# A two-layer graph network on one core: the feed-forward residual added by identity products on TensorE, and three steps moved in their engines' order

### Which function is being tuned?

```python
h    = elu(gat_heads(x, adj, W_heads, a_heads))      # 4 heads, 256 wide each
out  = elu(gat_heads(h, adj, W_out, a_out))          # one head, 256 wide
ffn  = maximum(out @ w1 + b1, 0) @ w2 + b2
y    = ffn + out                                     # the residual of the change
x    = layernorm(x + layernorm(y) * gamma + beta)
q, k, v = x @ Wq.T + bq, x @ Wk.T + bk, x @ Wv.T + bv   # 8 heads, 32 wide each
att  = softmax(mask(q k.T / sqrt(32))) @ v
x    = layernorm(x + att @ Wo.T + bo)
```

### Which lines change?

The four transposes, ScalarE's copy and GpSimd's two sums go. The feed-forward product stays open in PSUM, and each 128x128 block of the ELU output is added to it by two more products, the high and the low half of `gat2_g` as weights and an identity of type fp32r as the moving operand. VectorE adds `b2_r` itself. The high half (ScalarE) and the low half (VectorE) of `gat2_g` are no longer made at the end of the iteration that makes `gat2_g`, but at the start of the next: the high half behind the two `slope` copies, the low half between the two pairs of leaky and maximum steps. On ScalarE the scaling of the output moves from ahead of the x1 copy to behind the ELU exponential `gat_e` of graph 0.

```diff
@@ PRODUCTS
-    ("ffn1", "b4", "D", "hid_high"), ("wh2_0", "b5", "B", "wh2_ready_0"), ("h_t", "b7", "D", "h_t_ready"),
+    ("ffn1", "b4", "D", "hid_high"), ("wh2_0", "b5", "B", "wh2_ready_0"),
@@ build
+        ident_r = sb("ident_r", [P, P], F32R)
-        h_res = sb("h_res", [P, G, F])
@@ tensor engine
-            def split_product(dst, lhs, rhs):
+            def split_product(dst, lhs, rhs, last=True):
...
-                                       stop=(k == n - 1 and i == 2))
+                                       stop=(last and k == n - 1 and i == 2), skip_group_check=not last)
...
-                    pe.wait_ge(*read("h_t", it))
-                    ps = at("h_t")
-                    pe.wait_ge(dve_done["gat2_ready"], n_d)
-                    for b in range(G):
-                        for oc in range(KC):
-                            c = b * F + oc * P
-                            mm = pe.transpose(ps[:, c:c + P], gat2_g[:, oc, b, :], ident[:])
-                    mm.then_inc(pe_done["h_t_done"], 1)
-
                     pe.wait_ge(*read("ffn2", it))
                     ps = at("ffn2")
                     pe.wait_ge(dve_done["hid_low"], n_d)
                     for b in range(G):
                         mm = split_product(ps[:, b * F:(b + 1) * F], chunks(hid_p, lambda t, k: t[:, k, b, :]),
-                                           chunks(w2_w, lambda t, k: t[:, k, :]))
+                                           chunks(w2_w, lambda t, k: t[:, k, :]), last=False)
+                        for oc in range(KC):
+                            for i, part in enumerate(gat2_gp):
+                                mm = pe.matmul(ps[:, b * F + oc * P:b * F + (oc + 1) * P], part[:, oc, b, :], ident_r[:],
+                                               start=False, stop=(i == 1), skip_group_check=True)
                     mm.then_inc(pe_done["ffn2_done"], 1)
@@ scalar engine, behind the two slope copies
+                if D:
+                    act.wait_ge(dve_done["gat2_ready"], n_d)
+                    act.activation(gat2_gp[0][:], gat2_g, ACT.Copy).then_inc(act_done["gat2_high"], 1)
...
-                if D:
-                    act.wait_ge(pe_done["h_t_done"], n_d)
-                    act.activation(h_res[:].rearrange("p b n -> p (b n)"), at("h_t")[:], ACT.Copy)\
-                        .then_inc(act_done["h_t_ready"], 1)
...
@@ scalar engine: these three move from behind the output scaling to ahead of it
+                if D:
+                    act.wait_ge(pe_done["x1_t_done"], n_d)
+                    act.activation(x1_t[0][:].rearrange("p k b n -> p (k b n)"), at("x1_t")[:], ACT.Copy)\
+                        .then_inc(act_done["x1_t_high"], 1)
+                if B:
+                    act.wait_ge(pe_done["add2_scores_done"], n_b)
+                    for b in range(G):
+                        a = act.activation(add2_z[:, b], at("add2_scores")[:, b * P:(b + 1) * P], ACT.Identity,
+                                           bias=wh2[:, b, F:F + 1])
+                    a.then_inc(act_done["add2_sum_f"], 1)
+                if A:
+                    act.wait_ge(pe_done["gat_done_0"], n_a)
+                    act.activation(gat_e[:, 0, :], at("gat_0")[:], ACT.Exp, bias=-1.0).then_inc(act_done["gat_exp_0"], 1)
                 if E:
...
@@ scalar engine, end of the iteration
-                if B:
-                    act.wait_ge(dve_done["gat2_ready"], n_b)
-                    act.activation(gat2_gp[0][:], gat2_g, ACT.Copy).then_inc(act_done["gat2_high"], 1)
@@ gpsimd
-                    pool.wait_ge(act_done["h_t_ready"], n_d)
-                    for b in range(G):
-                        p = pool.tensor_tensor(h_res[:, b], h_res[:, b], b2_r[:], ALU.add)
-                    p.then_inc(pool_done["h_ready"], 1)
@@ vector engine, start of the iteration
                 if A:
-                    for hp in range(HA // 2):
...
+                    leaky_max(0)
+                if D:
+                    dve.wait_ge(act_done["gat2_high"], n_d)
+                    dve.tensor_tensor(flat(gat2_gp[1][:], "k b n"), flat(gat2_g, "k b n"),
+                                      flat(gat2_gp[0][:], "k b n").bitcast(F32), ALU.subtract).then_inc(dve_done["gat2_low"], 1)
+                if A:
+                    leaky_max(1)
...
-                    dve.wait_ge(pool_done["h_ready"], n_d)
-                    dve.tensor_tensor(y[:], at("ffn2")[:].rearrange("p (b n) -> p b n", b=G), h_res[:], ALU.add)\
+                    dve.tensor_tensor(y[:], at("ffn2")[:].rearrange("p (b n) -> p b n", b=G),
+                                      b2_r[:].unsqueeze(1).broadcast_to([P, G, F]), ALU.add)\
...
@@ vector engine, end of the iteration
-                    dve.wait_ge(act_done["gat2_high"], n_b)
-                    dve.tensor_tensor(flat(gat2_gp[1][:], "k b n"), flat(gat2_g, "k b n"),
-                                      flat(gat2_gp[0][:], "k b n").bitcast(F32), ALU.subtract).then_inc(dve_done["gat2_low"], 1)
```

More of the change, by code:

```diff
@@ L258, in sems @@
             return new
-        pe_done = sems("h_t_done ffn1_done f_t_done qk_scores_done_0 qk_scores_done_1 ffn2_done "
+        pe_done = sems("ffn1_done f_t_done qk_scores_done_0 qk_scores_done_1 ffn2_done "
                        "add_scores_done_0 add_scores_done_1 wh2_done_0 wh2_done_1 wh_done_0 wh_done_1 f2_t_done "
@@ L268, in build @@
                         "gat2_exp gat2_high slope_0 slope_1 add2_sum_f gat_exp_0 gat_exp_1 q_ready k_ready "
-                        "mha_t_high v_ready gat_high_0 out_ready h_t_ready")
+                        "mha_t_high v_ready gat_high_0 out_ready")
         dve_done = sems("x_t_low hid_low f_t_low qk_max_0 qk_max_1 y_ready y_stats y_mv "
@@ L278, in build @@
         pool_done = sems("xb_ready vare_ready rstd_ready vare1_ready rstd1_ready vare2_ready rstd2_ready "
-                         "shift2_ready minus_mean2 x1b_ready h_ready gat_low_0")
+                         "shift2_ready minus_mean2 x1b_ready gat_low_0")
         gat_high = [act_done["gat_high_0"], dve_done["gat_high_1"]]
@@ L393, in body @@
                 if it.first(1):
-                    pe.wait_ge(prepared["idents_ready"], 4)
+                    pe.wait_ge(prepared["idents_ready"], 5)
                     pe.wait_ge(prepared["mask_ready"], 1)
@@ L751, in body @@
                     act.activation(ident_b[:], ident[:], ACT.Copy).then_inc(prepared["idents_ready"], 1)
+                    act.activation(ident_r[:], ident[:], ACT.Copy).then_inc(prepared["idents_ready"], 1)
                     act.activation(pick_r[:], pick_f, ACT.Copy).then_inc(prepared["idents_ready"], 1)
@@ L763, in body @@
                         .then_inc(act_done["v_ready"], 1)
[L764 to L768, removed]
-                    for b in range(G):
-                        a = act.activation(out_s[:, par, b], y2[:, par, b], ACT.Identity, bias=shift2[:, b:b + 1],
-                                           scale=rstd2[:, b:b + 1])
-                    a.then_inc(act_done["out_ready"], 1)
                 if D:
@@ L785, in body @@
                     act.activation(gat_e[:, 0, :], at("gat_0")[:], ACT.Exp, bias=-1.0).then_inc(act_done["gat_exp_0"], 1)
+                if E:
+                    par = g["E"].base % 2
+                    act.wait_ge(pool_done["shift2_ready"], n_e)
+                    if g["E"].base >= 2:
+                        act.wait_ge(stored[par], g["E"].half().times(16).value())
+                    for b in range(G):
+                        a = act.activation(out_s[:, par, b], y2[:, par, b], ACT.Identity, bias=shift2[:, b:b + 1],
+                                           scale=rstd2[:, b:b + 1])
+                    a.then_inc(act_done["out_ready"], 1)
                 if it.first(1):
@@ L948, in body @@
                 if it.first(1):
-                    dve.wait_ge(prepared["idents_ready"], 2)
+                    dve.wait_ge(prepared["idents_ready"], 3)
                 if it.first(2):
@@ L960, in body, with leaky_max @@
                     dve.wait_ge(prepared["b1_ready"], 1)
-                if A:
-                    for hp in range(HA // 2):
[L963 to L970, removed]
+                def leaky_max(hp):
+                    dve.wait_ge(act_done[f"slope_{hp}"], n_a)
+                    p2 = flat(add_p[:, 2 * hp:2 * hp + 2], "h b m")
+                    dve.tensor_tensor(p2, at(f"add_scores_{hp}")[:], p2, ALU.max)\
+                        .then_inc(dve_done[f"leaky_{hp}"], 1)
+                    dve.wait_ge(dve_done[f"leaky_{hp}"], n_a)
+                    dve.tensor_reduce(add_max[:, hp * HA // 2 * G:(hp + 1) * HA // 2 * G],
+                                      add_p[:, 2 * hp:2 * hp + 2].rearrange("p h b m -> p (h b) m"), AX, ALU.max,
+                                      negate=True).then_inc(dve_done[f"add_max_{hp}"], 1)
+                if A:
+                    leaky_max(0)
[5 more added lines that the diff above has]
```

(1 more changed line is left out.)

### What does the profiler show before the change?

One profiled execution on the slowest core, in us unless ns is written; L12 is line 12 of the kernel. 1 busy time (PEld: TensorE's weight loads), 2 busy tenths in 40 slices (PEclk: granted clock), 3 DMA queues, 4 the chain that ended last, 5 costly groups with the idle time before them and its releaser, 6 DMA issues.

```text
span 1155.4 us, 27130 instructions
## 1 busy us (share of the span) xinstructions
PE 1096.5 (95%) x9688; PEld 1017.0 (88%) x9688; DVE 908.4 (79%) x2735; ACT 889.1 (77%) x2733; POOL 387.1 (34%) x496
## 2 busy tenths in 40 slices
PE   6889999999999999999999999999999999999874
PEld 5778999999999999999999999999999999999763
DVE  2557788888888888888888888888888888888753
ACT  4457778878887887888788788877877887788654
POOL 1333234232333433233343333334323233342321
PEclk9999999999999999999999999999999999999987
DMA  8000010000000000000000000000000000000000
GB/s 266 20 19 20 1 29 29 29 1 29 28 27 27 27 27 4 23 27 27 27 27 27 12 15 27 27 27 27 27 23 4 27 27 27 27 18 20 10 11 18
DMA packets 27874, 32.34 MB, mean 28 GB/s; under 512 B 2694, under 2 KB 23434, under 8 KB 27578
## 3 DMA queue, kind: packets, MB, share of 16 engines
q1 hardware_dynamic: 27184, 31.47, 8.8%
q10 hardware_dynamic: 650, 0.34, 0.1%
HBM read 23.41 MB, written 8.39 MB: 28 GB/s over the span
## 4 chain that ended last, share of the span: by engine, by line
PE 42%; DVE 38%; issue 7%; ACT 7%; POOL 5%; DMA 0%; DVEq 0%; POOLq 0%; ACTq 0%
PE b L383 17%; PE d L560 7%; DVE d L978 5%; PE d L383 5%; DVE stats L935 3%; PE b L646 3%; PE b L625 3%; DVE add_p L965 3%; DVE qk_max L978 3%; DVE qk_p L1013 3%; POOL rstd L858 2%; DVE add_p L1032 2%; DVE gat_gp_low L996 2%; DVE add_max L968 2%; ACT out_s L770 2%
## 5 line engine op out<-in xcount | busy, mean ns | idle before, releaser
L708 ACT ACTIVATE qk_p<-d,qk_max 128x128 f32<-128x128 f32 x512 | 179.3, 411 | 3.4 <-DVE qk_max L978 3.4
L879 POOL TENSOR_TENSOR h_res<-h_res,b_r 128x256 f32<-128x256 f32 x64 | 46.8, 752 | 305.2 <-ACT h_res L699 305.2
L383 PE MATMUL b<-wo_w_high,gat_gp_high 128*128 128x258 f32 x512 | 145.0, 283 | 2.5 <-DVE add_p L965 2.5
L856 POOL TENSOR_TENSOR vare<-mv,eps 128x2 f32<-128x2 f32 x96 | 62.2, 648 | 252.3 <-DVE mv L942 252.3
L383 PE MATMUL b<-wo_w_high,gat_gp_low 128*128 128x258 f32 x512 | 144.2, 282 | 0.0
L383 PE MATMUL b<-wo_w_low,gat_gp_high 128*128 128x258 f32 x512 | 144.1, 282 | 0.0
L718 ACT ACTIVATE wh<-d 128x1024 f32<-128x1024 f32 x64 | 65.7, 1027 | 93.1 <-PE d L383 93.1
L904 POOL TENSOR_TENSOR gat_gp_low<-gat_g,gat_gp_high 128x1024 fp32r<-128x1024 f32 x32 | 77.1, 2409 | 170.9 <-ACT gat_gp_high L803 170.9
L978 DVE CUSTOM_DVE_ANT_0 d<-d,mask 128x128 f32<-128x128 f32 x512 | 130.5, 331 | 2.0 <-issue 2.0
L560 PE MATMUL d<-add_pt,wh 128*128 128x128 f32 x1024 | 128.0, 278 | 3.2 <-ACT wh L718 3.2
L708 ACT ACTIVATION_READ_ACCUMULATOR qk_p<-d,qk_max 128x1 f32 x512 | 128.8, 252 | 0.0
(11 more groups left out here) (182 smaller groups left out, 3574.5 us busy)
## 6 DMA issues: line engine op xcount, KB each, us to landing
x_in<-in_xT SPq DMA_DIRECT2D x32, 256.0 KB, 3.1
x_res<-in_x SPq DMA_DIRECT2D x32, 256.0 KB, 3.2
out_x<-out_s SPq DMA_DIRECT2D x32, 256.0 KB, 2.2
gat_g<-in_W_headsT SPq DMA_DIRECT2D x1, 1024.0 KB, 5.2
wh<-in_W_heads SPq DMA_DIRECT2D x2, 512.0 KB, 7.9
qk_p<-in_W_outT SPq DMA_DIRECT2D x1, 1024.0 KB, 10.8
shared<-in_W_out SPq DMA_DIRECT2D x1, 1024.0 KB, 13.2
qk_pt<-in_w SPq DMA_DIRECT2D x2, 256.0 KB, 8.9
```

The lines of the kernel that those rows point to most:

```text
L383: mm = pe.matmul(dst, lhs[a][k], rhs[b][k], start=(k == 0 and i == 0), stop=(k == n - 1 and i == 2))
L708: a = act.activation(qk_p[:, r, ob, b, :], at(f"qk_scores_{half}")[:, j * P:(j + 1) * P], ACT.Exp, bias=mx[:, j:j + 1], scale=-1.0, accum_ ...
L856: pool.tensor_tensor(vare[:], var, eps[:], ALU.add).then_inc(vare_ready, 1)
L879: p = pool.tensor_tensor(h_res[:, b], h_res[:, b], b2_r[:], ALU.add)
```

### How fast was the old version?

| | before |
|---|---|
| median of 3 runs | 1158.05 us |
| the profiled execution: its time / its span | 1157.43 us / 1155.4 us |
| TensorE busy (matmul) | 1096.5 us, 95% |
| TensorE weight loads busy | 1017.0 us, 88% |
| VectorE busy | 908.4 us, 79% |
| ScalarE busy | 889.1 us, 77% |
| GpSimd busy | 387.1 us, 34% |
| one iteration from 560.0 to 593.5 us: TensorE / VectorE / ScalarE / GpSimd busy | 33.36 / 28.03 / 27.38 / 11.67 us of 33.50 |
| TensorE clock granted in it | 1.00 of full speed |

### What happened to the run time?

Slower: a run takes 2.9% more time than it did.

| | before | after |
|---|---|---|
| median | 1158.05 us | 1191.39 us (5 runs, 1189.87 to 1193.99) |
| ratio to before, 95% interval | | 1.0294 (1.0276 to 1.0312) |
| profiled execution: time / span | 1157.43 / 1155.4 us | 1191.39 / 1189.6 us |
| one iteration with all six stages at work | 33.53 us | 34.60 us |

The account below looks back on a forecast made before the run. The prediction took TensorE to bound the kernel at 33.5 us an iteration. Its sum was 1158 + 25 (scaling) + 9 (feed-forward), rounded down a little for slack to 1188 us, range 1166 to 1200.

Parts of the forecast that it names:

- the move of the output scaling on ScalarE: Scaling directly ahead of the second copy of transposed probabilities (L739): TensorE's product starts 0.8 us later, 31 times, 25 us.
- released by ScalarE already before the change: TensorE's product with the transposed probabilities: copy ends at 597.67, product starts at 597.80, so ScalarE's copy already releases it.
- no gap left until the iteration's end: ScalarE is packed from the copy of probabilities to the iteration's end, so nothing regains the 0.8 us.
- The identity products: Feed-forward on TensorE: four transposes, about 0.5 us, become eight products at 0.1 us each; 0.3 us more, 32 times, 9 us.
- The earlier start of VectorE gains slack only: VectorE's leaky steps start earlier, gaining slack only; the ELU's low half should still be ready before the first feed-forward product.
- the feed-forward part: The feed-forward's share of the forecast: 9 us over 32 iterations, TensorE's own time, from eight products replacing four transposes.
- What took work off other engines: ScalarE's copy, GpSimd's sums (its wait is off the path) and VectorE's wait for them bring nothing.

### Why the time came out near the forecast, and which of its terms did not

**Main cause: the move of the output scaling on ScalarE.** Undone alone in the changed kernel, it gives 1166.92 us against 1191.39 us: 24.5 of the 33.3 us. Done alone in the kernel before, it costs 19.4 us (1177.58 us). The two figures differ because the kernel before loses 0.22 us an iteration ahead of the product q, where the scaling holds up the x1 copy; the move wins that back, and in the changed kernel the moved halves of the ELU output have already won it. The forecast was that 1.00 us of scaling, put between the x1 copy and the copy of the transposed probabilities, would delay the product that reads these by about 0.8 us in 31 iterations, 25 us. The trace of the changed kernel has that product 4.65 us behind the x1 transposes, where the kernel before has 3.92 us, so 0.73 us, and the move alone makes an iteration 0.77 us longer: the mechanism and the size are right. The count is not. Between the profiled spans of the kernel before and of the move alone lie 21.2 us, of them 21.1 us in the 27 iterations in which all six stages work, and 0.1 us in the filling and emptying of the pipeline. So in the forecast's own terms its 25 us measured 19.4 us; that 24.5 us stands so near to it is luck.

The forecast took the product to be released by ScalarE already before the change. It started 0.13 us behind the copy's end and 0.21 us behind q's last product, and the traces do not tell which of the two held it; either way it had no slack. The forecast also said that ScalarE has no gap left until the iteration's end. It is packed from the x1 copy to the last copy of transposed weights, not beyond: behind that it stands idle for 0.26, 0.21 and 0.76 us in the kernel before. Up to there the claim was tested: with the scaling one place later the wait at the probabilities went, and 0.82 us of waiting appeared at the iteration's last product, which reads that last copy; the time stayed at 1190.07 us. So at both places tested inside that run the scaling costs the same; ahead of the run ScalarE stands idle for 1.80 us.

**The identity products were under-sized.** The forecast gave eight products at 0.1 us for four transposes at 0.5 us together: 0.3 us an iteration, 9 us in all. With the halves moved and the scaling in its old place, the kernel takes 1151.38 us with the transposes and 1166.92 us with the identity products: 15.5 us; an iteration goes from 33.20 to 33.65 us, 0.45 us. Two sizes in that step were off. The transposes were read from their 0.48 us to the next product, and 0.12 us of that was a wait for VectorE's low half of the hidden layer; without it, their four weight loads take 0.44 us. And a product costs 0.11 us, 0.90 us for the eight (two rows of 0.45 us). That makes 0.46 us. With the low half left out, so with four of the eight products, an iteration takes 33.19 us, the same as with the four transposes, though behind each row of identity products the next 256-column product still waits 0.17 us for its successor instead of 0.12 us. So it is the number of weight loads that counts here, and that delay is not a cost of its own.

The products cost that although they stream only 128 columns. The weight loads beside them start 0.11 us apart. The Trainium skill ("TensorE: Matmul & The Clock Gate", section "LDWEIGHTS (loading the stationary operand)") gives a load as its columns divided by 1.2, in ns, which makes an estimate of 107 ns for 128 columns. The spacing of the loads agrees with it; each single load lasts 0.19 us in the trace. The same page of the Trainium skill (section "Back-to-back issue gap") has 81 ns for a sustained product of 128 columns; here, with fp32r weights, it is 0.11 us, and the measurement decides.

**"The earlier start of VectorE gains slack only" was wrong.** Making the two halves of the ELU output later, alone in the kernel before, gives 1151.38 us: 6.7 us won, 0.33 us in each full iteration. It removes two waits of TensorE: 0.12 us ahead of the feed-forward product, and 0.22 us ahead of q, for the scaling's operands then come sooner and it no longer holds up the x1 copy. They come sooner because VectorE no longer stands idle for 0.70 us at the iteration's end, and because GpSimd's subtraction ahead of them takes 0.19 us instead of 0.80 us when it does not run beside VectorE's. Counted from the x1 transposes, the step behind that subtraction (`shift`) starts 1.21 us sooner: 0.60 us because the subtraction starts sooner, 0.61 us because it is shorter. That VectorE's idle time stands behind the first part follows from the order of the instructions and was not tested by itself.

**The total of the feed-forward part met its forecast by luck.** The kernel with the scaling put back takes 8.8 us more than before, and the forecast was 9 us. But the 27 full iterations have only 3.5 us of that (0.45 us lost and 0.33 us won in each). In the profiled executions, whose spans are 10.7 us apart, 1.7 us lie in the filling and 5.4 us in the emptying; there TensorE's granted clock was on average 0.85 of full speed (2.4 GHz) over a stretch of 30 us, against 0.94 in the same stretch of the kernel before. So the 0.45 us an iteration is the surer measure of the identity products, and the 15.5 us the less sure. Per full iteration the measured steps are -0.33 + 0.45 + 0.95 = +1.07 us. In whole times they are -6.7 + 15.5 + 24.5 = +33.3 us; these add up by construction, for each is the difference between one kernel and the next. In the other order, the scaling first, they are 19.4 us and then 13.8 us for all the rest, against 25 and 9 us in the forecast: the first too large and the second too small by about the same.

**What took work off other engines shows no gain**, as forecast: GpSimd and ScalarE lost 50.6 and 13.7 us of work. With the halves moved, the kernels with and without that relief differ by 0.45 us an iteration, and the four more weight loads already account for 0.46 us.

Two things stay open. The profiled spans before and after are 34.2 us apart: 29.1 us lie in the 27 full iterations, 3.4 us in the filling of the pipeline and 1.7 us in the emptying. The filling is 3.0 us longer with the halves moved alone, too; why was not followed up. And the halves moved alone suffice to win q's 0.2 us; whether the relief of GpSimd and ScalarE would do so too was not tried.

### What carries over to other kernels?

Where one engine is nearly full, look for short gaps by start times at each hand-over, and for the run of work on the helper engine that ends at that gap. An instruction off the critical path is free only in that helper's idle time; inside the run that TensorE waits for, this one cost nearly its length, and shifting it by one place only shifted the wait. Replacing a copy on an idle engine by products on the full engine is priced at the full engine's spacing, here 0.11 to 0.12 us for each weight load, although the product streams only 128 columns. Compare start-to-start times of single iterations, for whole times also hold filling and emptying. And price a bundle part by part: here the part that was forecast to bring only slack was the only gain, and the kernel with it alone is the fastest complete one measured, 1151.38 us.

### What did the runs show of the hardware that was not expected?

- A product of 128 moving columns with fp32r weights of 128 columns takes nearly the place of one with 256: 0.11 us against 0.12 us from start to start.
- Behind a row of such short products, the first 256-column product holds up the next for 0.17 us instead of 0.12 us, and behind float32 transposes for 0.19 to 0.20 us. It is no loss of its own: the weight loads go through at 0.11 to 0.12 us each all the while.
- A subtraction of 128x2 elements on GpSimd took 0.80 us where it ran beside a 128x512 subtraction on VectorE, and 0.19 us where VectorE stood idle (medians of all iterations of the two kernels: 0.82 and 0.19 us).
- TensorE's busy share did not show what could still be won: in the 27 full iterations before it counts as busy for 901.5 of 905.1 us, and with the halves moved alone these take 8.7 us less. The Trainium skill ("Perfetto Trace Analysis", section "Identifying the Most-Contended Engine") warns that the busy share of matmuls is not a good measure of how close a kernel is to its roofline; the start times here bear that out.
